# A float32 transformer block with cross-attention, attention and a mixture of experts on one Trainium2 core: rotary products shared by two heads, value products of the second half made early, and the first expert tokens loaded by the router

## The chip, the cores and the metric

The kernel runs on one core of a Trainium2 chip. The metric is the device time of one execution in microseconds (us), as the median of the runs. The engines of the core are named as in the profile: PE (TensorE: matrix products and transposes), PEld (its weight loads), DVE (VectorE), ACT (ScalarE), POOL (GpSimd) and SP (SyncE, which here only issues DMAs). All engines run their own instruction streams and meet through semaphores.

## The reference

For x of 16 x 64 tokens of width 1024 the block computes, each step added to x:

```
q_c = layernorm(x) @ W_dq                      # 1024 tokens x 384
q_nope, q_rope = q_c @ W_uq, rope(q_c @ W_qr)  # 16 heads of 128 and of 64
kv_c = ctx @ W_kvc                             # contexts of 512 rows x 256
score = (q_nope.k_nope + q_rope.k_rope)*scale  # each query sees 9 rows of its context at most
x += softmax(score) @ (kv_c @ W_uv) @ W_o
x += attention(layernorm(x))                   # 16 heads of 64, along the batch
x += experts(layernorm(x))                     # top 6 of 32, hidden 704, and a shared expert
```

## The kernel before

Everything is float32. Where a product must be exact it is split: an operand is copied with rounding to a matrix format (`_hi`, on ACT or POOL), the rest is `value - hi` (`_lo`, on DVE), and three products hi*hi, lo*hi and hi*lo are summed in one PSUM bank. A plain float32 matmul shows in the trace as two matmuls.

The program is a row of stages with a barrier after each. The first part runs twice, for half 0 and half 1 of the batches (8 batches, 512 tokens each): `queries`, `contexts`, `merge`. Then follow `heads` (second attention), `route` (router) and `experts`. The order on each engine is written out by hand.

- `queries`: after the normalised tokens are turned and multiplied with W_dq, a loop goes over 16 heads. Per head PE makes `nope` (9 matmuls of 512 columns into bank 0), the rotary product (9 into bank 1; its 128 rows are the head's 64 and the same 64 with halves swapped, which doubles the work) and the product with W_uk (two times 3, into banks 2 and 3). ACT rounds the nope result (`qn_hi`, L224), rounds the next head's weights (`w_hi`, L215) and copies bank 2 to `qa`; DVE makes `qn_lo` (L186), `w_lo` (L178), multiplies bank 1 with the rotary table into `qr` (L191), and copies bank 3 to `qa` (L195). SP loads 512 KB of weights a head.
- `contexts`: 16 steps. A step makes the rotated keys (`keys`, L625), `scores` (L639, L641), a softmax on DVE with the exponential on ACT, the turned probabilities (L650), and the weighted sum (`weighted`, L660). Between these PE makes 16 matmuls of `latents` (L602) for the step 4 later. In half 0 the last four steps make the first four latents of half 1; in half 1 they make none.
- `merge`: `values` (L807) multiplies each head's 512 columns of `qa` with its 128 KB of W_uv in plain float32, in a ring of 4 banks; then PE waits for all splits of the result (`o_lo`) and multiplies with W_o.
- `route`: SP loads the rows, POOL stores the normalised rows to `xn3` in DRAM, then DVE runs a long chain of small operations that builds the list of expert items.
- `experts`: items of up to 256 or 320 tokens, the first 8 for the shared expert. Each engine first reads 11 class limits from `bounds` into registers (`class_bounds`, L1640). POOL gathers the tokens of an item by an indirect DMA into `e_x` (L1703); PE turns them (`turn_tokens`, L1952) and multiplies (`gate_up`, L1971, L1973; `down`, L1986 on).

## Time and profile before

| | before |
|---|---|
| runs | 3592.25, 3601.46, 3597.43 us; median 3597.43 |
| profiled execution | 3593.84 us, of which 3592.2 us span |
| PE busy | 3314.1 us (92%), mean granted clock 0.952 |
| DVE, ACT, POOL busy | 2174.8, 1601.2, 758.6 us |
| first load of head weights, half 0 | at 30.5 us |
| last addition of merge, half 1 | at 1108.9 us |
| first store of route | at 1549.7 us |
| last store of normalised rows in route, issued | at 1702.5 us |
| first load of the class limits in experts | at 1748.3 us |

Busy shares are averages over stages with different limits; a change in one stage is to be read from the rows of that stage. A granted clock of 1.00 is 2.4 GHz, of 0.50 it is 1.2 GHz. The duration of one matmul in the trace includes its way through the array, so the distance from start to start is the price of one in a row of them.

### The profile page before, as it was taken

The page shows a single profiled execution, that of the slowest core. Times are in us where ns is not written, and L with a number is a line of the kernel's source. Part 1 is how long each engine was busy: PE and PEld are TensorE (multiplying, and loading weights), DVE is VectorE, ACT ScalarE, POOL GpSimd, SP SyncE. Part 2 cuts the span into 40 slices and gives each one's busy share as a digit, 9 for nine tenths or more (in the row PEclk, how much of TensorE's full clock was granted, in tenths as well). Part 3 has the DMA queues.
Part 4 walks back from the last instruction along what each step waited for, and adds up shares of the span by engine and source line. Part 5 has one row for each costly group of instructions (what it writes and reads, how often), then busy time and mean ns, then how long its engine had stood idle before and what let it go on. Part 6 is the DMA issues. An engine that isn't in the chain of part 4 may idle for free. (4 is left out here: it accounts for less than half of the span.)

```text
span 3592.2 us, 60087 instructions
## 1 busy us (share of the span) xinstructions
PE 3314.1 (92%) x19590; PEld 2902.8 (81%) x19590; DVE 2174.8 (61%) x3482; ACT 1601.2 (45%) x2926; POOL 758.6 (21%) x884
## 2 busy tenths in 40 slices
PE   7999997799696999989499999999999999999997
PEld 6788776688665999945488888888888999999986
DVE  4466533466434666512677664577777777777777
ACT  3233322233221233321366653555566656666665
POOL 0144200144201322111033321111111111222222
PEclk9999998899598999879699999999999999999998
DMA  2533332333034545343377766577777778888887
GB/s 98 158 119 114 103 118 101 103 120 102 18 126 129 168 145 154 97 155 137 111 224 226 230 209 201 188 240 246 245 245 241 246 249 249 260 271 266 261 286 262
DMA packets 228984, 648.40 MB, mean 181 GB/s; under 512 B 26416, under 2 KB 78032, under 8 KB 228848
## 3 DMA queue, kind: packets, MB, share of 16 engines
q1 hardware_dynamic: 192608, 532.16, 44.0%
q0 software_dynamic: 34128, 110.29, 12.6%
q10 hardware_dynamic: 2112, 4.19, 0.3%
q8 instruction: 79, 1.29, 0.1%
q14 instruction: 57, 0.47, 0.0%
HBM read 575.71 MB, written 70.93 MB: 180 GB/s over the span
## 5 line engine op out<-in xcount | busy, mean ns | idle before, releaser
L1971 PE MATMUL bank<-e_xT,e_gu_hi 128*128 128x512 f32 (+8 forms) x3344 | 710.2, 354 | 8.2 <-DVE e_xT L1792 4.5
L1782 DVE TENSOR_TENSOR e_gu_lo<-raw,e_gu_hi 128x1024 fp32r<-128x1024 f32 x446 | 537.0, 1224 | 131.9 <-ACT e_gu_hi L1870 127.5
L1971 PEld LDWEIGHTS bank<-e_xT,e_gu_hi 128*128 128x128 f32 x3344 | 563.6, 189 | 55.3 <-issue 5.8
L1870 ACT ACTIVATE e_gu_hi<-raw 128x1024 fp32r<-128x1024 f32 x446 | 462.4, 1053 | 123.1 <-DMA raw<-in_e_w 70.3
L1973 PEld LDWEIGHTS bank<-e_xT,e_gu_lo 128*128 128x128 f32 x3344 | 436.2, 191 | 14.5
L1973 PE MATMUL bank<-e_xT,e_gu_lo 128*128 128x256 f32 (+8 forms) x3344 | 440.6, 274 | 0.0
L1782 DVE TENSOR_TENSOR e_dn_lo<-raw,e_dn_hi 128x1024 fp32r<-128x1024 f32 x240 | 294.2, 1226 | 101.4 <-ACT e_dn_hi L1870 95.6
L1986 PE MATMUL bank<-e_dn_hi,e_hT 128*128 128x512 f32 (+1 forms) x780 | 317.4, 407 | 10.0 <-POOL e_wcol L1708 7.9
L1988 PE MATMUL bank<-e_dn_hi,e_hT 128*128 128x512 f32 (+1 forms) x780 | 309.5, 397 | 0.0
L1987 PE MATMUL bank<-e_dn_lo,e_hT 128*128 128x512 f32 (+1 forms) x780 | 309.1, 396 | 0.0
L1870 ACT ACTIVATE e_dn_hi<-raw 128x1024 fp32r<-128x1024 f32 x240 | 252.6, 1052 | 37.8 <-DMA raw<-in_e_w 24.4
L602 PE MATMUL bank<-a_wkvc,a_cT 128*128 128x256 f32 x1024 | 240.4, 385 | 1.9 <-DVEq L99 1.9
L1730 POOL DMA_INDIRECT out<-e_y,e_sidx x78 | 134.4, 1723 | 428.7 <-DMA out<-e_y,e_sidx 209.6
L602 PEld LDWEIGHTS bank<-a_wkvc,a_cT 128*128 128x128 f32 x1024 | 190.7, 192 | 25.2 <-issue 2.3
L934 POOL CAST h_w_hi<-h_raw 128x1024 fp32r<-128x1024 f32 x96 | 105.8, 1103 | 431.1 <-PE bank L1136 253.9
L1708 POOL COPY e_gidx<-e_tab 128x1 int32 x88 | 49.7, 569 | 630.4 <-PE bank L1952 578.8
L1986 PEld LDWEIGHTS bank<-e_dn_hi,e_hT 128*128 128x128 f32 (+1 forms) x780 | 147.1, 189 | 40.5 <-DVE e_dn_lo L1782 5.3
L1988 PEld LDWEIGHTS bank<-e_dn_hi,e_hT 128*128 128x128 f32 (+1 forms) x780 | 146.8, 188 | 35.8
L1987 PEld LDWEIGHTS bank<-e_dn_lo,e_hT 128*128 128x128 f32 (+1 forms) x780 | 147.4, 189 | 30.3
L1884 ACT ACTIVATE e_gl<-bank 128x256 f32<-128x256 f32 (+8 forms) x228 | 77.9, 342 | 204.5 <-PE bank L1973 204.4
L433 POOL TENSOR_TENSOR c_gap<-c_jbig,c_late 128x288 f32<-128x288 f32 x32 | 21.6, 674 | 658.2 <-DVE c_late L463 438.7
L428 POOL DMA_INDIRECT c_kvg<-tmp_kvr,c_gidx x128 | 132.8, 1038 | 57.9 <-issue 31.5
(312 smaller groups left out, 6230.5 us busy)
## 6 DMA issues: line engine op xcount, KB each, us to landing
raw<-in_e_w SPq DMA_DIRECT2D x686, 512.0 KB, 4.3
h_raw<-in_heads_w SPq DMA_DIRECT2D x96, 512.0 KB, 3.8
a_cT<-in_ctxT SPq DMA_DIRECT2D x32, 1024.0 KB, 6.5
q_hw<-in_head_w SPq DMA_DIRECT2D x32, 512.0 KB, 3.5
m_raw<-in_wo SPq DMA_DIRECT2D x64, 256.0 KB, 2.6
tmp_kvr<-c_row SPq DMA_DIRECT2D x32, 384.0 KB, 7.1
q_x<-in_x SPq DMA_DIRECT2D x8, 512.0 KB, 3.5
m_wv<-in_head_v SPq DMA_DIRECT2D x32, 128.0 KB, 2.0
```

Source lines behind the costliest of these rows:

```text
L428: g.indirect_dma_start(kvg[k][:, m, :], None, kvr[k // 2][:, :], bass.IndirectOffsetOnAxis(ap=gidx[:, k, m:m + 1], axis=0)).then_inc(g_in[ ...
L602: mm = pe.matmul(ps[LAT[i]][:, t * KVC:(t + 1) * KVC], cT[i][:, k, t * P:(t + 1) * P], wkvc[:, k, :], start=(k == 0), stop=(k == KC - 1))
L934: g.tensor_copy(w[j % HRING][0][:], raw[j % HRING][:]).then_inc(s.w_hi, 1)
L1730: q.indirect_dma_start(d.out[:, :], bass.IndirectOffsetOnAxis(ap=sidx[0:rows_in(m), m:m + 1], axis=0), y[0:rows_in(m), m, :], None, comput ...
L1782: v.tensor_tensor(w_at(j)[1][:], raw_at(j)[:], w_at(j)[0][:], ALU.subtract).then_inc(s.w_lo, 1)
L1870: act.activation(w_at(j)[0][:], raw_at(j)[:], ACT.Copy).then_inc(s.w_hi, 1)
L1884: act.activation(gl[:, 0:n], ps[2 * (c % 2)][:, BLK:BLK + n], ACT.Copy).then_inc(s.g_half, 1)
L1971: pe.matmul(out[:, :, 0:n], w[0][:, k, :], xT[:, k, :, 0:n], start=(k == 0), stop=False)
L1973: mm = pe.matmul(out[:, 0, 0:n], w[1][:, k, :], xT[:, k, 0, 0:n], start=False, stop=(k == KC - 1))
L1986: pe.matmul(acc, hT[:, c, 0, cols], w[0][:, of_n], start=(c == 0), stop=False)
L1987: pe.matmul(acc, hT[:, c, 0, cols], w[1][:, of_n], start=False, stop=False)
L1988: pe.matmul(acc, hT[:, c, 1, cols], w[0][:, of_n], start=False, stop=False)
```

## The change

1. `queries` works on pairs of heads. One rotary product of 9 matmuls makes the 64 rows of both heads; the swap of halves is done by DVE, which now writes each head's `qr` in three multiplications (`turn`: 64, 32 and 32 rows). The weights of a pair come as 1024 and 640 columns instead of twice 1024, split in three pieces (768, 256, 640). The results `nope` and `qa` have banks of their own for both heads; the copies to `qa` are all on ACT. The rotary table is 64 KB instead of 256 KB.
2. In half 1, the last four steps of `contexts` make the values of the first 6 batches (384 columns), 4 heads a step, from `qa`, which is final for them; ACT copies them to `qr`. `merge` of half 1 then multiplies 128 columns a head and splits the early part out of `qr`. `merge` writes its sum over `x`, so that `y` is gone, and its W_o product waits for the split of each head in turn, in both halves.
3. `route` loads the first 256 rows of `xn3` on SP after the last store, ahead of the first expert weights; the first item needs no gather. PE reads the class limits after it has turned the first tokens, POOL after the gather of the second item, and SP, DVE and ACT only after the last shared item.

```diff
+EARLY_B = (UNITS - SLOTS) // 2
...
-        hw = [sb(f"hw{i}", [P, 1024]) for i in range(2)]
-        w = [pair(f"w{i}", [P, 1024]) for i in range(2)]
-        qn = pair("qn", [P, HT])
-        hw_in = (s.hw_in0, s.hw_in1)
+        UK, WIDTH = (2 * QC, QC), (2 * QC + KVC, QC + KVC)
+        hw = [sb(f"hw{i}", [P, WIDTH[i]]) for i in range(2)]
+        w = [pair(f"w{i}", [P, WIDTH[i]]) for i in range(2)]
+        qn = [pair(f"qn{i}", [P, HT]) for i in range(2)]
+        hw_in, hw_free = (s.hw_in0, s.hw_in1), (s.hw_free0, s.hw_free1)
+        NOPE, TURNED, QA, PAIRS = (0, 6), 1, ((2, 3), (4, 5)), XH // 2
...
+                def split(side, cols, count):
+
+                    v.wait_ge(s.w_hi, count)
+                    v.tensor_tensor(w[side][1][:, cols], hw[side][:, cols], w[side][0][:, cols], ALU.subtract).then_inc(s.w_lo, 1)
+
+                def release(side, count):
+
+                    v.wait_ge(s.w_lo, count)
+                    v.sem_inc(hw_free[side], 1)
+
+                def split_qn(side, count):
+
+                    v.wait_ge(s.qn_hi, count)
+                    v.tensor_tensor(qn[side][1][:], ps[NOPE[side]][:], qn[side][0][:], ALU.subtract).then_inc(s.qn_lo, 1)
+
+                def turn(p, side):
+
+                    first = side * R
+                    for to, at_row, n, k in ((0, 0, R, 0), (R, R // 2, R // 2, 1), (R + R // 2, 0, R // 2, 1)):
+                        rows = slice(first + at_row, first + at_row + n)
+                        op = v.tensor_tensor(qr[to:to + n, :, at(2 * p + side), :].rearrange("p b h q -> p b (h q)"),
+                                             ps[TURNED][rows, :].rearrange("p (b q) -> p b q", q=LQ),
+                                             cst.rope_q[rows, k, :].unsqueeze(1).broadcast_to([n, HALF_B, LQ]), ALU.mult)
+                    return op
+
+                split(0, slice(0, UK[0]), 1)
+                split(0, slice(UK[0], WIDTH[0]), 2)
+                release(0, 2)
+                split(1, slice(0, WIDTH[1]), 3)
+                release(1, 3)
+
+                def body(p, follows):
+                    split_qn(0, 2 * p + 1)
+                    v.wait_ge(s.rope_done, p + 1)
+                    turn(p, 0)
                     if follows:
...
+                        split(0, slice(0, UK[0]), 3 * p + 4)
+                    split_qn(1, 2 * p + 2)
+                    turn(p, 1).then_inc(s.rope_free, 1)
+                    if follows:
+                        split(0, slice(UK[0], WIDTH[0]), 3 * p + 5)
+                        release(0, 3 * p + 5)
+                        split(1, slice(0, WIDTH[1]), 3 * p + 6)
+                        release(1, 3 * p + 6)
+
+                each_pair(v, body)
...
+                def take(p, side):
+
+                    for c in range(CC):
+                        act.wait_ge(s.qa_done, 4 * p + 2 * side + c + 1)
+                        act.activation(qa[:, c, :, at(2 * p + side), :].rearrange("p b h q -> p b (h q)"),
+                                       ps[QA[side][c]][:].rearrange("p (b q) -> p b q", q=LQ), ACT.Copy).then_inc(s.qa_free, 1)
...
+                def body(p, follows):
+                    round_qn(p, 0)
                     if follows:
...
+                        act.wait_ge(s.rope_done, p + 1)
+                        split(0, slice(0, UK[0]), p * 16 + 32)
+                    round_qn(p, 1)
+                    take(p, 0)
+                    if follows:
+                        act.wait_ge(s.qa_done, 4 * p + 2)
+                        split(0, slice(UK[0], WIDTH[0]), p * 16 + 32)
+                    take(p, 1)
+                    if follows:
+                        act.wait_ge(s.qa_done, 4 * p + 4)
+                        split(1, slice(0, WIDTH[1]), p * 16 + 32)
+
+                each_pair(act, body)
...
+                def body(p, follows):
                     qc = [[z[:, m, :] for z in qcT] for m in range(QCC)]
...
+                    part = lambda side, first, n: [[z[:, first + m * P:first + (m + 1) * P] for z in w[side]] for m in range(n)]
+
+                    def nope(side):
+                        product(ps[NOPE[side]][:], part(side, 0, QCC), qc).then_inc(s.nope_done, 1)
+
+                    def to_latents(side):
+                        pe.wait_ge(s.qn_lo, 2 * p + side + 2)
+                        for c in range(CC):
+                            product(ps[QA[side][c]][:], part(side, UK[side] + c * P, 1), [[z[:] for z in qn[side]]]).then_inc(s.qa_done, 1)
+
+                    pe.wait_ge(s.w_lo, 3 * p + 1)
+                    pe.wait_ge(s.qn_lo, 2 * p + 1)
+                    nope(0)
+                    pe.wait_ge(s.rope_free, p + 1)
+                    product(ps[TURNED][:], part(0, QC, QCC), qc).then_inc(s.rope_done, 1)
+                    pe.wait_ge(s.w_lo, 3 * p + 3)
+                    nope(1)
+                    pe.wait_ge(s.qa_free, 4 * p + 1)
+                    to_latents(0)
+                    to_latents(1)
...
+        early = last == UNITS
+        v_in = (s.v_in0, s.v_in1, s.v_in2, s.v_in3)
+        wv = [sb(f"wv{i}", [P, CC * P]) for i in range(SLOTS if early else 0)]
...
+                if early:
+                    for h in range(XH):
+                        if h >= SLOTS:
+                            sp.wait_ge(s.v_done, h - SLOTS + 1)
+                        sp.dma_start(wv[h % SLOTS][:], d.head_v[h]).then_inc(v_in[h % SLOTS], 16)
...
+                def take_values(h):
+
+                    act.wait_ge(s.v_done, h + 1)
+                    act.activation(qr[:, 0:EARLY_B, h, :], ps[LAT[h % 2]][:, 0:EARLY_B * LQ].rearrange("p (b q) -> p b q", q=LQ), ACT.Copy)\
+                        .then_inc(s.v_taken, 1)
+
                 def step(u, b, k, latents, gathers, follows):
                     act.wait_ge(s.kr_raw, u + 1)
                     act.activation(k2[:, 0], kr[:], ACT.Copy).then_inc(s.kr_hi, 1)
+                    if early and not latents:
+                        for h in range(4 * k, 4 * k + 2):
+                            take_values(h)
                     act.wait_ge(s.shifted, u + 1)
                     act.activation(sc[:], sc[:], ACT.Exp).then_inc(s.exp_done, 1)
+                    if early and not latents:
+                        for h in range(4 * k + 2, 4 * k + 4):
+                            take_values(h)
...
+                def values(h):
+
+                    pe.wait_ge(v_in[h % SLOTS], (h // SLOTS + 1) * 16)
+                    if h >= 2:
+                        pe.wait_ge(s.v_taken, h - 1)
+                    for c in range(CC):
+                        mm = pe.matmul(ps[LAT[h % 2]][:, 0:EARLY_B * LQ], wv[h % SLOTS][:, c * P:(c + 1) * P], qa[:, c, 0:EARLY_B, h, :],
+                                       start=(c == 0), stop=(c == CC - 1))
+                    mm.then_inc(s.v_done, 1)
...
+                    elif early:
+                        pe.wait_ge(s.out_taken, 2 * u + 2)
+                        pe.wait_ge(s.lat_taken, last + 2)
+                        for h in range(4 * k, 4 * k + 2):
+                            values(h)
                     scores(u)
                     if more:
                         latents(u + 4, k % 2, range(5, 14))
+                    elif early:
+                        for h in range(4 * k + 2, 4 * k + 4):
+                            values(h)
...
-        y = sb("y", [P, TILES, D])
+        DONE_B = EARLY_B if half else 0
+        late = slice(DONE_B * LQ, HT)
+        soon = slice(0, DONE_B * LQ)
...
+                    part = lambda k, cols: oT[k][:, at(h), cols].rearrange("p h m -> p (h m)")
+                    if DONE_B:
+                        v.wait_ge(s.e_hi, h + 1)
+                        v.tensor_tensor(part(1, soon).rearrange("p (b q) -> p b q", q=LQ),
+                                        qr[:, 0:DONE_B, at(h), :].rearrange("p b h q -> p b (h q)"),
+                                        part(0, soon).rearrange("p (b q) -> p b q", q=LQ), ALU.subtract)
                     v.wait_ge(s.o_hi, h + 1)
-                    v.tensor_tensor(oT[1][:, at(h), :].rearrange("p h m -> p (h m)"), ps[4 + i][:],
-                                    oT[0][:, at(h), :].rearrange("p h m -> p (h m)"), ALU.subtract).then_inc(s.o_lo, 1)
+                    v.tensor_tensor(part(1, late), ps[4 + i][:, late], part(0, late), ALU.subtract).then_inc(s.o_lo, 1)
...
+                    part = lambda cols: oT[0][:, at(h), cols].rearrange("p h m -> p (h m)")
+                    if DONE_B:
+                        act.activation(part(soon).rearrange("p (b q) -> p b q", q=LQ),
+                                       qr[:, 0:DONE_B, at(h), :].rearrange("p b h q -> p b (h q)"), ACT.Copy).then_inc(s.e_hi, 1)
                     act.wait_ge(s.o_done, h + 1)
                     act.sem_inc(s.wv_free, 1)
-                    act.activation(oT[0][:, at(h), :].rearrange("p h m -> p (h m)"), ps[4 + i][:], ACT.Copy)\
-                        .then_inc(s.o_hi, 1)
+                    act.activation(part(late), ps[4 + i][:, late], ACT.Copy).then_inc(s.o_hi, 1)
...
-                pe.wait_ge(s.o_lo, XH + RING)
                 for n in range(2):
                     for h in range(XH):
+                        if n == 0:
+                            pe.wait_ge(s.o_lo, RING + h + 1)
...
+                sp.wait_ge(s.x3_st, TT * 16)
+                for m in range(2):
+                    sp.dma_start(first_x[:, m, :], d.xn3[m * P:(m + 1) * P, :]).then_inc(first_in, 16)
...
-        def each_item(engine, body, at_class, first=0):
+        def each_item(engine, body, at_class=None, first=0):
...
+            at_class = at_class or class_bounds(engine)
...
-                gather(0)
+                after(0)
                 at_class = class_bounds(q)
-                after(0)
...
-                        pe.wait_ge(s.x_in, i * 32 + 32)
+                        if isinstance(i, int) and i == 0:
+                            pe.wait_ge(first_in, 32)
+                        else:
+                            pe.wait_ge(s.x_in, i * 32)
...
                 turn_tokens(0, 0)
                 turn_tokens(0, 1)
+                at_class = class_bounds(pe)
...
+    o["head_wa"] = c(np.concatenate([uq[0::2], qr, uk[0::2]], 2))
+    o["head_wb"] = c(np.concatenate([uq[1::2], uk[1::2]], 2))
```

The first place is DVE in the loop of `queries`. Before, for one head (names: `q_w` the weights, `q_qn` the nope result, `a_qr` and `a_qa` what `contexts` reads):

```order
L186 TENSOR_TENSOR q_qn_lo<-bank,q_qn_hi 128x512
L177 REGISTER_ALU
L178 TENSOR_TENSOR q_w_lo<-q_hw,q_w_hi 128x1024
L191 ISA
L191 TENSOR_TENSOR a_qr<-bank,a_rope_q 128x8x64
L194 ISA
L195 ISA
L195 COPY a_qa<-bank 128x8x64
```

After, the first head of a pair and the start of the second:

```order
L190 TENSOR_TENSOR q_qn_lo<-bank,q_qn_hi 128x512
L210 REGISTER_ALU
L197 ISA
L197 TENSOR_TENSOR a_qr<-bank,a_rope_q 64x8x64
L197 ISA
L197 TENSOR_TENSOR a_qr<-bank,a_rope_q 32x8x64
L197 ISA
L197 TENSOR_TENSOR a_qr<-bank,a_rope_q 32x8x64
L179 ISA
L180 TENSOR_TENSOR q_w_lo<-q_hw,q_w_hi 128x768
L189 REGISTER_ALU
L190 TENSOR_TENSOR q_qn_lo<-bank,q_qn_hi 128x512
```

Instead of one multiplication and one copy a head there are three multiplications, and they stand ahead of the weight split and of the second head's `qn_lo`.

The second place is PE at the start of one of the last four steps of `contexts` in half 1. Before, the scores (L639) follow on the keys (L625):

```order
L625 MATMUL bank<-c_kT,c_wkr_hi 128x288
L625 MATMUL bank<-c_kT,c_wkr_lo 128x288
L625 MATMUL bank<-c_kT,c_wkr_hi 128x288 x2
L625 MATMUL bank<-c_kT,c_wkr_lo 128x288
L625 MATMUL bank<-c_kT,c_wkr_hi 128x288
L639 MATMUL bank<-c_kT,c_qs_hi 128x144 x2
```

After (the keys are L708, the scores L722):

```order
L708 MATMUL bank<-c_kT,c_wkr_hi 128x288
L708 MATMUL bank<-c_kT,c_wkr_lo 128x288
L708 MATMUL bank<-c_kT,c_wkr_hi 128x288 x2
L708 MATMUL bank<-c_kT,c_wkr_lo 128x288
L708 MATMUL bank<-c_kT,c_wkr_hi 128x288
L686 MATMUL bank<-a_qa,c_wv 128x384 x4
L722 MATMUL bank<-c_kT,c_qs_hi 128x144 x2
```

The values of two heads (`c_wv`, two matmuls a head) stand between; the same row stands once more between the scores and the turned probabilities.

The third place is PE at the start of `experts`. Before, the last of 11 loads of `bounds`, the turned tokens, and the first product:

```order
L1640 TENSOR_LOAD bounds
L1640 ISA x2
L1640 TENSOR_LOAD bounds
L1640 ISA x2
L1952 MATMUL bank<-ident,e_x 128x128 x16
L1645 UNCONDITIONAL_BRANCH
L1645 ISA
L1960 ISA
L1971 MATMUL bank<-e_xT,e_gu_hi 128x512 x8
```

After (11 such loads follow in all):

```order
L1412 UNCONDITIONAL_BRANCH
L2042 UNCONDITIONAL_BRANCH
L2056 MATMUL bank<-ident,e_x 128x128 x16
L1745 TENSOR_LOAD bounds
L1745 ISA x2
L1745 TENSOR_LOAD bounds
```

The turned tokens now stand ahead of the loads, the first product still behind them.

## Rows read from the trace of the kernel before

**Rows 1.** Busy time by stretch, whole core (window, us, engines, PEclk, DMA share, GB/s)
```profile
51.00:137.00 86.00, 86.00 (x381) 71.21 (x380) 49.20 (x62) 32.82 (x46) 0.00 (x0) 1.00 0.38 122
884.00:899.00 15.00, 14.16 (x100) 12.52 (x99) 10.51 (x22) 4.87 (x11) 6.79 (x9) 1.00 0.15 41
920.00:942.00 22.00, 14.75 (x72) 13.96 (x72) 10.96 (x22) 4.80 (x10) 6.79 (x9) 0.50 0.07 21
989.00:1021.00 32.00, 30.48 (x64) 13.16 (x64) 13.14 (x20) 11.52 (x20) 0.00 (x0) 0.91 0.50 158
```

**Rows 2.** Timeline, one head of the queries' loop (start, us, engine, line, op)
```profile
79.97 0.84 PE L259 MATMUL bank<-q_qcT_hi,q_w_hi 128*128 128x512 f32 x3
80.16 0.60 ACT L224 ACTIVATE q_qn_hi<-bank 128x512 fp32r<-128x512 f32 x1 [2.02 <-PE bank L259]
...
83.22 0.69 DVE L191 TENSOR_TENSOR a_qr<-bank,a_rope_q 128x512 f32 x1 [0.25 <-DVE q_w_lo L178]
83.83 0.68 DVE L195 COPY a_qa<-bank 128x512 f32 x1
...
85.41 0.84 PE L259 MATMUL bank<-q_qcT_hi,q_w_hi 128*128 128x512 f32 x3
```

**Rows 3.** Groups by shape: a weight split on DVE
```profile
L178 DVE TENSOR_TENSOR q_w_lo<-q_hw,q_w_hi 128x1024 fp32r<-128x1024 f32 x32 | 39.2, 1226 | 7.7 <-ACT q_w_hi L215 7.7
```

**Rows 4.** Timeline, DVE in a step of contexts
```profile
901.07 0.45 DVE L492 TENSOR_TENSOR c_kr<-c_rp 64x288 f32<-64x288 f32 x1
901.53 0.45 DVE L493 TENSOR_TENSOR c_kr<-c_rp 64x288 f32<-64x288 f32 x1
```

**Rows 5.** Timeline, SP at the start
```profile
0.92 0.40 SPq L2032 DMA_DIRECT2D ident<-in_ident  x1
3.21 0.34 SPq L2049 DMA_DIRECT2D a_rope_q<-in_rope_q  x1
...
6.19 0.33 SPq L150 DMA_DIRECT2D q_x<-in_x  x1
```

**Rows 6.** Timeline of PE, contexts of half 1: a step's keys, and its parts
```profile
883.42 0.35 PE L625 MATMUL bank<-c_kT,c_wkr_hi 128*128 128x288 f32 x1
...
899.06 0.35 PE L625 MATMUL bank<-c_kT,c_wkr_hi 128*128 128x288 f32 x1
...
942.06 0.55 PE L625 MATMUL bank<-c_kT,c_wkr_hi 128*128 128x288 f32 x1
...
946.78 0.68 PE L639 MATMUL bank<-c_kT,c_qs_hi 128*128 128x144 f32 x2 [2.98 <-issue]
...
963.76 0.55 PE L625 MATMUL bank<-c_kT,c_wkr_hi 128*128 128x288 f32 x1
```

**Rows 7.** Waits, last four steps of contexts, half 1 (total, times, longest)
```profile
PE bank L650 <- DVE c_sc L518: 15.5, 4, 4.2
```

**Rows 8.** Timeline of PE, the two merges
```profile
458.51 0.50 PE L819 MATMUL bank<-m_w_hi,m_oT_hi 128*128 128x512 f32 x1 [1.50 <-DVE m_oT_lo L747]
...
989.21 30.48 PE L807 MATMUL bank<-a_qa,m_wv 128*128 x64 [3.97 <-DMA m_wv<-in_head_v]
...
1021.19 0.49 PE L819 MATMUL bank<-m_w_hi,m_oT_hi 128*128 128x512 f32 x1 [1.50 <-DVE m_oT_lo L747]
```

**Rows 9.** Timeline of PE, plain float32 matmuls of 128 columns
```profile
26.88 5.62 PE L249 MATMUL bank<-q_xT,q_wdq 128*128 128x128 f32 x48 [1.27 <-ACT q_xT L209]
```

**Rows 10.** The page's DMA issues (KB each, us to landing)
```profile
m_wv<-in_head_v SPq DMA_DIRECT2D x32, 128.0 KB, 2.0
```

**Rows 11.** The loads of the class limits on PE's queue (ns, first and last start)
```profile
L1640 PEldq TENSOR_LOAD <-bounds x11: 293/301/489, 1748.4 to 1755.1; - x11
```

**Rows 12.** Timeline, the start of experts
```profile
1760.30 3.67 PE L1952 MATMUL bank<-ident,e_x 128*128 128x128 f32 x16 [20.94 <-DMA e_x<-tmp_xn,e_gidx]
...
1765.47 3.78 PE L1971 MATMUL bank<-e_xT,e_gu_hi 128*128 128x512 f32 x8 [1.50 <-DVE e_xT L1792]
```

**Rows 13.** Timeline, ACT where the first item behind the shared ones starts
```profile
2167.78 0.44 ACT L1895 ACTIVATE e_sg<-bank 128x320 f32<-128x320 f32 x1 [4.62 <-PE bank L1966]
```

135 lines of the change are left out of this document (49 added, 86 removed).

## Prediction

> **What bounds the kernel now.** I read the page first: PE is busy 92% of the span, so a microsecond is won only where PE loses work or waits. Then the busy time by stretch, for the three stages that the change touches [rows 1]: in the queries' loop PE is busy all 86 of 86 us at a clock of 1.00. In contexts of half 1 it is busy 14.16 of 15 us at 1.00 as long as latents are made, and 14.75 of 22 at 0.50 in the last four steps, which make none. In merge of half 1 it is busy 30.48 of 32. Last the timelines and waits of each place. The reader is to see two kinds of gain: matmuls that leave a stretch where PE is the bound, and four slow steps that are slow because PE had little to do.
>
> **1. Queries.** PE starts one head at 79.97 and the next part that corresponds at 85.41 [rows 2]: 5.44 us for 24 matmuls, 0.2267 each, 10.88 a pair. A pair now has 39 matmuls: 9 nope, 9 rotary, 9 nope, 4 times 3. That is 8.84 us, 2.04 less, if nothing new is waited for. But DVE does more. The rotary group ends 18 x 0.2267 = 4.08 us after the pair's start and is seen 0.19 later (PE went on at 79.97, ACT began at 80.16 [rows 2]), at 4.27. Then DVE makes three multiplications. Each has 512 columns, as L191 with its 0.69 us [rows 2]; that it covers 64 or 32 rows instead of 128 saves nothing: L492 with 64 rows takes 0.45 for 288 columns [rows 4], which is where the line through 0.69 for 512 and 1.23 for 1024 columns of 128 rows [rows 2, 3] ends up. Do they overlap as L191 and L195, which start 0.61 apart for 0.69 long [rows 2]? The nearest row says no: L492 writes rows 0 to 63, L493 rows 64 to 127, and they start 0.46 apart for 0.45 long [rows 4]; the three pieces of `turn` also change rows each time. So 3 x 0.70 = 2.10.
>
> The Trainium skill says the same, in "VectorE: DVE Perf Modes", section "Two Vector instructions with no wait between them": an instruction whose inputs or output start in another group of 32 partitions than the last one's is held until all earlier ones are finished. By this rule, the spacing is 0.70, and by the overlap seen at L191 it would be 0.61; the trace agrees with the rule at L492.
>
> After them stands the split of 768 columns: between 0.69 for 512 and 1.23 for 1024 [rows 2, 3], 0.96, with the next start 0.08 earlier, 0.88. Then `qn_lo` of the second head, 0.69, and 0.05 for the semaphores: 4.27 + 2.10 + 0.88 + 0.69 + 0.05 = 7.99. PE would want that result after 33 matmuls, at 7.48. So it waits 0.51 a pair and the period is 9.35, 1.53 less than before; eight pairs give 12.3, and 0.3 more because the last has no split: 12.6. DVE's whole work of a pair, six multiplications 4.2, two `qn_lo` 1.3, three splits with two waits for its own end 2.7, is 8.2 of 9.35, so DVE is not the bound. ACT has six roundings or copies of 0.60 [rows 2] and three splits, some 5.6 us. The loop also starts 0.3 earlier (its first weight piece is 768 columns), and the table is 64 KB as `ident`: SP goes on 2.29 us after issuing that and 2.98 after the old table [rows 5], 0.7. Together 13.6 a half, **27.2 us** for both. Ends of the range: PE never waits, 17.3 a half; DVE is the bound at 10 us a pair, 8 a half.
>
> **2. Contexts of half 1.** A step with latents takes 899.06 - 883.42 = 15.64, one of the last four 963.76 - 942.06 = 21.70, and the two from 899.06 to 942.06 take 21.5 each [rows 6]. The slow steps have fewer matmuls, but at half the clock [rows 1], and PE stands still 2.98 between keys and scores [rows 6] and 15.5/4 = 3.9 ahead of the turned probabilities [rows 7]. Four heads of values fill these: 64 matmuls of merge took 30.48 us [rows 8], at most 0.476 each; 384 of 512 columns make it 0.357, four a head 1.43, two heads 2.9. So each pair of heads fits its gap, and PE has nearly as much to do as with latents. I take the step of 15.64: 4 x 5.9 = 23.6 won, less 0.7 because the first values wait for a load of 128 KB that is issued only after the last store and needs 2.0 us to land [rows 10]: **22.9 us**. What hides the added ACT copies is its idle time ahead of the exponential. Ends: 15 (the clock needs a while to come back) and 25.
>
> **3. Merge.** In half 1 the stretch from the first value to the first W_o matmul is 1021.19 - 989.21 = 32.0 [rows 8]. Now a head has 4 matmuls of 128 columns, 5.62/48 = 0.117 each [rows 9], 0.47. The ring of four then decides: load 2.0 [rows 10], matmuls 0.47, 0.19 to be seen, 0.25 of hand-over make 2.9 for four heads, 0.72 a head; DVE's two splits (384 and 128 columns, 0.48 and 0.21 by the two lengths of rows 2 and 3) come to 0.69, just below. Sixteen heads: 11.5, and 0.3 for the first round; the wait of 1.50 at the end [rows 8] is gone. One more for a clock that may start low: 12.8, so **19.2 us** less. In half 0 only the 1.50 goes [rows 8]: **1.5 us**. Writing over `x` costs nothing: each half of it is stored after its own sum. Ends: 16 and 22 for both.
>
> **4. Experts.** The stage starts at 1748.4. PE's tokens came at 1760.30 and the first product at 1765.47, 5.17 later [rows 12]. The tokens now lie ready, so turning ends at 1753.6; but the 11 loads of limits, 0.67 apart from 1748.4 to 1755.1 [rows 11], 7.4 in all, now stand behind the turning. They can begin between 1750 (PE's queue ran ahead of its array) and 1752.1 (after the 3.67 of rows 12), and end between 1757.4 and 1759.5. I take 1758: **7.5 us**. If the loads hid wholly it would be 11.9. The weights keep up: four pieces lie ready, and ACT and DVE now start at once. The loads on SP, DVE and ACT move to where the ninth item starts. ACT has 4.62 us idle there [rows 13], so its 6 to 7 us make it some 2 late, while PE has four products ahead of it before it needs a bank back, each over 2 us (the first part of the first took 3.78 [rows 12], at a low clock). Cost nothing; without that cover up to 7. The first expert weights are loaded later, but from the last store of normalised rows, issued at 1702.5 (table of the profile), to 1748 there are 45 us for 3 MB.
>
> **Sum.** 27.2 + 22.9 + 19.2 + 1.5 + 7.5 = 78.3. From the profiled execution, 3593.84, this leaves 3515.5. The median shown is 3.6 above that execution, so I forecast **3519 us**.
>
> **The rivals.** *The clock stays low in the last four steps* (for it: it is 0.50 there now and pauses of 0.5 and 1.5 us would remain a step; against: at 0.50 the values take 5.1 us a gap, which leaves PE no pause at all, and steps with latents hold 1.00 [rows 1]). Then each step is 21.5 + (5.1 - 3.0) + (5.1 - 3.9) = 24.8, 13 us slower in all instead of 22.9 faster: 3519 + 36 = 3555. Chance 0.09.
>
> The Trainium skill speaks for this one: "TensorE: Matmul & The Clock Gate", section "A second HAM failure mode: psum-queue depth-cycling", tells of a kernel whose clock swings because of many short pauses between groups. The steps with latents have such pauses too and show 1.00, so here the trace is against it.
>
> *The class limits are paid again*: 11 loads on three engines at the ninth item stall PE for the 7 us that were won, 3526 to 3533; for it, all three stand at once; against, the slack above. Chance 0.06. *All ends at their good side* (no waits in queries, loads hidden): 34.6 + 25 + 22 + 11.9 = 93.5, 3504. Chance 0.07. *Slower*: the multiplications from one group of rows of PSUM to another of SBUF cost far more than any row shows. There are 96; at 0.70 DVE has 1.1 us of room a pair, so at 0.70 + (78.3 / 16 + 1.1) / 6 = 1.70 us each the whole gain is gone. The nearest rows (0.45 for 288 columns across row groups [rows 4]) are on the line of the others, so 0.01. *It does not do what it says*, because the early values wait for their loads in each step and come too late: steps stay at 21.5, 3542. Chance 0.03.
>
> **How the numbers follow.** The forecast itself, all five terms inside their ends, gets 0.74. The terms' ends do not fall together; low side about 3503, high side 3519 + 11 (queries) + 8 (contexts) if two go wrong. The range 3503 to 3538 leaves out the low clock, the late values and the slower case, 0.13, and some of the unknown. A measurement of this kernel tells 0.3%, 11 us, from no change. Every case but one is faster by more: faster 0.98, same 0.01, slower 0.01.
>
> **What would show it.** In the queries a pair every 9.35 us, with PE waiting once a pair for DVE's `qn_lo`, about 0.5; 8.84 or 10 would say that the multiplications are priced wrongly. In contexts the last four steps 15.6 apart at a clock near 1.00, no wait for the loads but the first. In merge of half 1 some 13 us from the first value to the first W_o matmul. In experts the first product some 10 us after the stage starts, with the loads of the limits as its last wait, and no gap of PE at the ninth item. The forecast is wrong if the clock falls in those four steps, or if DVE's row pieces cost other than 0.70.

## The result and the profile after

The changed kernel takes 3537.78 us (median of 4 runs, 3534.26 to 3542.69) against 3597.99 before: ratio 0.9835, 95% interval 0.9817 to 0.9853. That is 60 us faster, with 78 forecast, at the edge of the range. The profiled executions are 3593.84 and 3536.63, spans 3592.2 and 3535.0, so 57.2 us are to be found between them.

First the gain is put down to stages, by what TensorE starts in both traces. Each cell is a distance between two such starts or ends.

| stretch | before | after | gain | forecast |
|---|---|---|---|---|
| start to the end of the queries' loop, half 0 | 137.93 | 126.13 | 11.8 | 13.6 |
| to the first W_o matmul of merge, half 0 | 320.58 | 319.21 | 1.4 | 1.5 |
| to the end of the queries' loop, half 1 | 228.46 | 216.89 | 11.6 | 13.6 |
| to the end of contexts, half 1 | 298.27 | 289.39 | 8.9 | 22.9 |
| to the first W_o matmul, half 1 | 35.95 | 20.79 | 15.2 | 19.2 |
| to the start of experts | 727.21 | 723.39 | 3.8 | 0 |
| to the first product of experts | 17.07 | 7.86 | 9.2 | 7.5 |
| to the end | 1826.73 | 1831.34 | -4.6 | 0 |

The two lines without a forecast can't be told from scatter: in the fourteen kernels below, nearly all of which differ from this one only elsewhere, the sixth stretch takes 723 to 728 us and the last one 1826 to 1833, and the kernel before lies within both. The forecast gains add up to 78.3, the measured ones to 57.2. Of the 21 us that are missing, contexts lack 14.0, merge of half 1 lacks 4.0 and the queries lack 3.8, while experts gave 1.7 more.

Busy time by stretch, changed kernel: the queries' loop, contexts' four steps without latents, the values of merge (window, us, engines, granted clock, DMA share, GB/s; compare [rows 1]):
```profile
49.50:126.00 76.50, 73.25 (x312) 57.85 (x312) 59.40 (x87) 40.53 (x68) 0.00 (x0) 1.00 0.38 119
873.00:894.00 21.00, 17.02 (x96) 13.28 (x95) 11.12 (x24) 6.85 (x15) 8.99 (x11) 0.85 0.35 100
894.00:914.00 20.00, 17.68 (x90) 14.58 (x90) 10.76 (x22) 6.27 (x14) 7.14 (x10) 0.76 0.20 55
914.00:934.00 20.00, 18.00 (x91) 14.59 (x91) 10.44 (x22) 7.00 (x16) 2.56 (x4) 0.76 0.10 27
934.00:952.00 18.00, 15.28 (x72) 11.92 (x70) 7.50 (x17) 5.00 (x10) 0.00 (x0) 0.78 0.00 1
955.00:973.00 18.00, 13.13 (x67) 11.41 (x68) 11.01 (x28) 10.91 (x30) 0.00 (x0) 0.78 0.65 184
```
In the four steps the clock is neither 0.50, as before, nor 1.00, as forecast: 0.76 to 0.85. TensorE's timeline shows where it goes. L708 are a step's keys, L675 the latents (here the nine matmuls behind the scores), L686 the early values, L733 the turned probabilities, L698 the turned contexts, L743 the weighted sums:
```profile
858.36 0.35 PE L708 MATMUL bank<-c_kT,c_wkr_hi 128*128 128x288 f32 x1
...
865.05 4.09 PE L675 MATMUL bank<-a_wkvc,a_cT 128*128 128x256 f32 x18
...
873.99 0.35 PE L708 MATMUL bank<-c_kT,c_wkr_hi 128*128 128x288 f32 x1
...
876.97 4.51 PE L686 MATMUL bank<-a_qa,c_wv 128*128 128x384 f32 x8 [1.98 <-DMA c_wv<-in_head_v]
...
883.96 2.79 PE L686 MATMUL bank<-a_qa,c_wv 128*128 128x384 f32 x8
...
888.01 0.63 PE L733 MATMUL bank<-ident,c_sc 128*72 128x128 f32 x4 [1.27 <-DVE c_sc L579]
...
888.48 0.92 PE L698 MATMUL bank<-ident,c_kvg 72*128 72x72 f32 x12
...
890.14 0.30 PE L743 MATMUL bank<-c_pT_hi,c_kg_hi 72*128 72x128 f32 x1 [0.74 <-DVE c_pT_lo L589]
...
894.33 0.55 PE L708 MATMUL bank<-c_kT,c_wkr_hi 128*128 128x288 f32 x1
...
913.81 0.55 PE L708 MATMUL bank<-c_kT,c_wkr_hi 128*128 128x288 f32 x1
...
933.07 0.55 PE L708 MATMUL bank<-c_kT,c_wkr_hi 128*128 128x288 f32 x1
```
The last step with latents takes 15.63 us (858.36 to 873.99), then come 20.3, 19.5 and 19.3. Behind the scores the latents had 4.09 us of matmuls, two heads of values have 2.79; the difference is the pause that opens there. Two pauses are left in each of the first three steps: 1.3 to 1.6 us ahead of the turned probabilities, 0.74 ahead of the weighted sums. The fourth, which has no contexts to turn, has 0.85 and 1.50. Behind them the clock falls to its lower level, 0.50: weighted sums that take 2.86 us with latents take 4.4 to 5.4, a matmul of keys 0.55 instead of 0.35, the first two heads of values 3.2 to 4.5 instead of 2.79. Then it is 1.00 again for the scores and the next two heads, until the next pair of pauses.

In the queries, rows of one pair on ScalarE, VectorE and TensorE (compare [rows 2]):
```profile
80.66 0.60 ACT L244 ACTIVATE q_qn_hi<-bank 128x512 fp32r<-128x512 f32 x1 [0.74 <-PE bank L302]
...
82.81 2.08 DVE L197 TENSOR_TENSOR a_qr<-bank,a_rope_q 64x512 f32 x3 [0.83 <-PE bank L302]
83.29 0.85 ACT L239 ACTIVATE q_w_hi<-q_hw 128x768 fp32r<-128x768 f32 x1 [2.03 <-DMA q_hw<-in_head_wa]
84.74 0.60 ACT L244 ACTIVATE q_qn_hi<-bank 128x512 fp32r<-128x512 f32 x1 [0.61 <-PE bank L302]
...
84.91 0.96 DVE L180 TENSOR_TENSOR q_w_lo<-q_hw,q_w_hi 128x768 fp32r<-128x768 f32 x1
85.78 0.68 DVE L190 TENSOR_TENSOR q_qn_lo<-bank,q_qn_hi 128x512 fp32r<-128x512 f32 x1
...
86.52 0.50 PE L302 MATMUL bank<-q_qn_hi,q_w_hi 128*128 128x512 f32 x1 [0.46 <-DVE q_qn_lo L190]
...
88.01 0.39 PE L302 MATMUL bank<-q_qcT_hi,q_w_hi 128*128 128x512 f32 x1
```
The pair that began at 78.40 ends at 88.01: 9.61, forecast 9.35. The three multiplications take 2.08 to 2.11, forecast 2.10.

In merge of half 1, SyncE's queue (SPq) and the values (compare [rows 8]):
```profile
953.33 1.75 SPq L821 DMA_DIRECT2D m_wv<-in_head_v  x4
...
955.13 1.86 SPq L826 DMA_DIRECT2D m_raw<-in_wo  x4
955.65 3.78 PE L908 MATMUL bank<-a_qa,m_wv 128*128 x16 [4.03 <-DMA m_wv<-in_head_v]
...
957.33 12.74 SPq L821 DMA_DIRECT2D m_wv<-in_head_v  x12
...
962.27 0.71 PE L908 MATMUL bank<-a_qa,m_wv 128*128 x4 [2.84 <-DMA m_wv<-in_head_v]
...
972.41 0.47 PE L921 MATMUL bank<-m_w_hi,m_oT_hi 128*128 128x512 f32 x1
```
VectorE's two splits of a head (L842 the early 384 columns, L846 the other 128), and the busy time while the first four heads are made:
```profile
958.92 0.55 DVE L842 TENSOR_TENSOR m_oT_lo<-a_qr,m_oT_hi  x1
...
959.38 0.28 DVE L846 TENSOR_TENSOR m_oT_lo<-bank,m_oT_hi 128x128 f32 x1
```
```profile
955.65:959.40 3.75, 3.75 (x16) 3.49 (x16) 1.45 (x5) 2.00 (x6) 0.00 (x0) 0.50 0.89 255
```
The fifth head's load is issued at 957.33, behind four W_o pieces, and used 4.9 us later. Values to W_o take 16.8 us, forecast 12.8, before 32.0.

In experts, first the limits' loads, then the timeline (compare [rows 11, 12]):
```profile
L1745 PEldq TENSOR_LOAD <-bounds x11: 293/301/484, 1695.9 to 1702.7; - x11
```
```profile
1695.80 3.65 PE L2056 MATMUL bank<-ident,e_x 128*128 128x128 f32 x16 [8.98 <-PEq L100]
...
1700.11 0.69 DVE L1895 TENSOR_TENSOR e_xT<-bank,e_xT 128x512 fp32r<-128x512 f32 x1 [0.16 <-ACT e_xT L1980]
...
1703.66 1.64 PE L2075 MATMUL bank<-e_xT,e_gu_hi 128*128 128x512 f32 x3 [4.22 <-DVE e_gu_lo L1885]
...
2103.11 2.61 PE L2070 MATMUL bank<-e_xT,e_gu_hi 128*128 128x320 f32 x16 [1.22 <-DVE e_xT L1895]
```
The loads begin beside the turning, and the last of them starts at 1702.7, 1 us ahead of the product. The row of the product names VectorE's split (L1885), but that one was done at 1698.1 and the turned tokens (L1895) at 1700.8, so the loads of the limits are the last wait, as forecast. At the ninth item, where three engines now load the limits, TensorE waits 1.22 us; at that place before, 1.23.

### The profile page after: what moved, and what is told of

Its sections match the earlier page's. It is cut to its first block, busy times and chain, and to the rows that moved or that the text cites. A ratio compares the mean times of both kernels' runs of the same rounds, so it can differ in the third digit from the quotient of the medians.

```text
span 3535.0 us, 60242 instructions
## 1 busy us (share of the span) xinstructions
PE 3278.2 (93%) x19510; PEld 2872.3 (81%) x19510; DVE 2194.1 (62%) x3546; ACT 1626.6 (46%) x3006; POOL 759.1 (21%) x880
## 3 DMA queue, kind: packets, MB, share of 16 engines
q0 software_dynamic: 33840, 109.24, 12.8%
## 4 chain that ended last, share of the span: by engine, by line
PE 46%; DMA 3%; issue 1%; DVE 1%; ACT 0%; POOL 0%; POOLq 0%; SPq 0%; DVEq 0%; ACTq 0%
PE bank L2075 16%; PE bank L2077 9%; PE bank L2090 5%; PE bank L2092 5%; PE bank L2091 5%; PE bank L2070 2%; PE bank L2056 2%; DMA raw<-in_e_w 2%; PE bank L2095 1%; PE bank L2094 1%; DMA out<-e_y,e_sidx 1%; DVE e_gu_lo L1885 0%; ACT e_gu_hi L1972 0%; DVE e_dn_lo L1885 0%; POOL tmp_slots L1868 0%
## 5 line engine op out<-in xcount | busy, mean ns | idle before, releaser
L1885 DVE TENSOR_TENSOR e_gu_lo<-raw,e_gu_hi 128x1024 fp32r<-128x1024 f32 x446 | 537.7, 1225 | 131.2 <-ACT e_gu_hi L1972 126.0
L2075 PEld LDWEIGHTS bank<-e_xT,e_gu_hi 128*128 128x128 f32 x3344 | 564.2, 189 | 57.2 <-DVE e_gu_lo L1885 7.3
L1885 DVE TENSOR_TENSOR e_dn_lo<-raw,e_dn_hi 128x1024 fp32r<-128x1024 f32 x240 | 294.1, 1225 | 99.0 <-ACT e_dn_hi L1972 93.0
L675 PE MATMUL bank<-a_wkvc,a_cT 128*128 128x256 f32 x1024 | 240.9, 385 | 1.8 <-ACTq L601 1.8
L675 PEld LDWEIGHTS bank<-a_wkvc,a_cT 128*128 128x128 f32 x1024 | 190.9, 193 | 25.2 <-issue 2.2
```

The lines of the kernel that those rows point to most:

```text
L675: mm = pe.matmul(ps[LAT[i]][:, t * KVC:(t + 1) * KVC], cT[i][:, k, t * P:(t + 1) * P], wkvc[:, k, :], start=(k == 0), stop=(k == KC - 1))
L1885: v.tensor_tensor(w_at(j)[1][:], raw_at(j)[:], w_at(j)[0][:], ALU.subtract).then_inc(s.w_lo, 1)
L2075: pe.matmul(out[:, :, 0:n], w[0][:, k, :], xT[:, k, :, 0:n], start=(k == 0), stop=False)
```

## Experiments

All kernels are edits of the changed one. Ratios are to the kernel before, in runs on the same chip; from one group of runs to another the kernel before took 3590.5 to 3598.0, so small differences between two edits are read from the stretches of the traces and not from the times.

**no_early**: without the early values.
```
-        early = last == UNITS
+        early = False
-        DONE_B = EARLY_B if half else 0
+        DONE_B = 0
```


> The changed kernel without its early values: contexts of half 1 and merge of half 1 work as before the change, the rest as changed. What the prediction priced at 22.9 + 19.2 us is taken out. By the prediction this kernel would be 42 us slower than the changed one (3537.8 + 42 = 3580). By the two traces, set against each other stage by stage, the contexts' last four steps and the merge gave only 8.6 + 15.2 = 23.8 us, which gives 3561.6. If it is nearer to 3580, something that the early values cost elsewhere (the clock at a later stage, the longer life of the rotary tile) was missed.

Measured 3559.88, ratio 0.9901 (0.9881 to 0.9921), 22.1 above the changed kernel. The reading stage by stage holds, and no cost of the early values elsewhere is seen. Here the four steps and what follows to the end of contexts take 86.1 us, as before the change, against 77.6.

**fill_both**: matmuls that nobody reads, in both pauses.
```
+ def fill(bank, n):
+     for _ in range(n):
+         pe.matmul(ps[bank][:, 0:KVC], cT[0][:, 0, 0:P], wkvc[:, 0, :], start=True, stop=True)
  ... scores(u) ...
-     values(h)
+     values(h, 3 if h % 2 == 0 else 0)      # fill(bank, 3) ahead of its own matmuls
  ... turn_gathered(u + 1, k + 1) ...
+     pe.wait_ge(s.v_taken, 4 * k + 4)
+     fill(LAT[0], 2)
  weighted(u)
```


> The changed kernel, with matmuls that nobody reads in two pauses of TensorE in each of the last four steps of contexts of half 1: three (1.36 us at 0.454 each) after the scores, where it stands still 1.26 to 1.58 us ahead of the turned probabilities, and two (0.9 us) where it stands still 0.74 us ahead of the weighted sums. Theory A: these two pauses let the granted clock fall (0.74 to 0.84 in these steps), and the fall costs 4.3 us a step. Then the clock holds near 1.00, the steps are 15.7 apart, and the time is 3537.8 - 17 = 3521. Theory B: the clock falls because of what runs there (the matmuls of the values, 384 columns by four passes, in place of latents), or because it has not come back from something earlier. Then the extra work changes nothing or adds up to 5 us: 3538 to 3543, clock still 0.75.

Measured 3525.56, ratio 0.9808 (0.9788 to 0.9829): 12.2 us faster by adding work. The interval of this ratio overlaps that of the changed kernel (0.9817 to 0.9853), but the trace leaves no doubt: the stretch to the end of contexts in half 1 takes 278.3 us, against 289.4 in the changed kernel and 288.8 to 295.9 in the four kernels below that leave these four steps alone. The busy time of its four steps:
```profile
873.00:894.00 21.00, 18.84 (x114) 14.94 (x113) 11.29 (x24) 7.73 (x17) 8.81 (x11) 0.92 0.34 97
894.00:910.00 16.00, 15.41 (x99) 12.11 (x97) 10.76 (x22) 6.38 (x15) 7.21 (x10) 1.00 0.21 63
910.00:926.00 16.00, 15.71 (x99) 12.35 (x99) 10.72 (x23) 6.80 (x15) 2.83 (x5) 1.00 0.15 44
926.00:942.00 16.00, 13.60 (x78) 10.24 (x76) 7.22 (x17) 4.84 (x10) 0.00 (x0) 1.00 0.00 1
```
From the second step on the clock is 1.00, and the steps take 15.9 and 15.6. Theory A (the two pauses let the clock fall) holds. The first takes 19.0, with the wait for the load in it.

**one_three**: the same work spread one and three.
```
- for h in range(4 * k, 4 * k + 2): values(h)          # ahead of the scores
+ for h in range(4 * k, 4 * k + 1): values(h)
- for h in range(4 * k + 2, 4 * k + 4): values(h)      # behind them
+ for h in range(4 * k + 1, 4 * k + 4): values(h)
```


> The changed kernel with the four heads of values of a step spread one and three instead of two and two: one between keys and scores, three between scores and turned probabilities. The work is the same, and so is the sum of the pauses, about 2.5 us a step, but they lie elsewhere: some 1.7 us ahead of the scores, none ahead of the turned probabilities, 0.74 ahead of the weighted sums. If the two pauses that follow each other closely (1.3 and 0.74 us, 2.1 apart) are what lets the clock fall, it holds here and the time is about 3522. If only the sum of the idle time over a step counts, nothing changes: 3538, clock 0.75. The steps with latents have one pause of 0.82 ahead of the scores and a clock of 1.00.

Measured 3531.91, ratio 0.9821 (0.9802 to 0.9839), steps of 19.1, 18.3 and 16.3: between the two. Where the pauses lie matters, with nothing added, but the clock still falls: the keys of the second and third step take 0.55.

**fill_scores** and **fill_weighted**: each pause filled alone.

> The changed kernel with only the first of the two pauses of the last four steps filled: three matmuls that nobody reads behind the scores; the 0.74 us ahead of the weighted sums stay. With both filled, steps two to four took 15.9, 15.6 and some 15.6 us instead of 19.5, 19.3 and 20. If it takes both pauses together to let the clock fall, these steps are as short here, and the time is near 3526. If the pause of 0.74 alone does it, they stay at 19 to 20 and the time at 3536 to 3540.

> The changed kernel with only the second of the two pauses filled: two matmuls that nobody reads ahead of the weighted sums; the 1.3 to 1.6 us ahead of the turned probabilities stay. If it takes both pauses together, the steps two to four take 15.7 to 16 us and the time is near 3526. If the longer pause alone lets the clock fall, they stay at 19 to 20 us and the time at 3536 to 3540.

fill_scores: 3528.89, ratio 0.9820 (0.9803 to 0.9836), steps 19.3, 16.8, 17.3. fill_weighted: 3522.23, ratio 0.9795 (0.9775 to 0.9815), steps 19.5, 15.9, 15.6. The second step of fill_weighted (L739 the turned probabilities, L704 the turned contexts, L683 the filler):
```profile
904.37 0.63 PE L739 MATMUL bank<-ident,c_sc 128*72 128x128 f32 x4 [1.58 <-DVE c_sc L579]
...
904.84 0.92 PE L704 MATMUL bank<-ident,c_kvg 72*128 72x72 f32 x12
...
905.60 1.08 PE L683 MATMUL bank<-a_wkvc,a_cT 128*128 128x256 f32 x4
```
```profile
893.00:909.00 16.00, 14.13 (x94) 11.02 (x92) 10.76 (x22) 6.16 (x14) 7.23 (x10) 1.00 0.23 63
909.00:925.00 16.00, 14.45 (x96) 11.33 (x95) 10.44 (x22) 6.18 (x15) 3.62 (x6) 1.00 0.16 47
```
TensorE stands still 1.58 us and the clock stays at 1.00. So the longer pause alone does no harm, and 0.9 us of matmuls ahead of the weighted sums bring all that both fillers bring: the stretch to the end of contexts takes 278.3 us in both. With the longer pause filled instead (fill_scores) it takes 281.3, 8 us less than in the changed kernel, and the clock falls in part (0.86 to 0.94). The full loss takes both pauses. With the short one alone some of it remains.

**moved_latents** and **one_pause**: the converse, in steps whose clock was 1.00.
```
  one step:      ahead of scores   behind them    ahead of weighted sums
  changed        range(0, 5)       range(5, 14)   range(14, 16)
  moved_latents  range(0, 9)       range(9, 16)   -
  one_pause      range(0, 7)       range(7, 14)   range(14, 16)
```


> The converse of the filled pauses, in steps whose clock is 1.00: the changed kernel with the 16 matmuls of latents of a step spread 9 and 7 over the first two places, and none ahead of the weighted sums, instead of 5, 9 and 2. The work is the same, but TensorE now has pauses of about 0.9 us ahead of the turned probabilities and 0.74 us ahead of the weighted sums, in 28 steps, and 1.0 us of matmuls ahead of the scores where 0.8 us was a pause. If such a pair of pauses lets the clock fall, these steps go from 15.64 to 19 or 20 us and the kernel to 3538 + 28 x 4 = 3650. If the clock holds, a step is longer only by the pauses that are not covered, about 1.6 - 0.8 = 0.9 us: 3538 + 25 = 3563, with the clock of these steps still 1.00. Then idle time in a step and not the place of the pauses decides, since a step keeps 14 of 16 us busy.

> The changed kernel with the 16 matmuls of latents of a step spread 7, 7 and 2 instead of 5, 9 and 2. Where they stood 9, 7 and 0 (pauses of 0.92 and 0.65 us), a step took 18.7 us instead of 15.64 and the kernel 3615. Here the pause of 0.9 us ahead of the turned probabilities remains, but none ahead of the weighted sums; the pause of 0.8 us ahead of the scores is closed instead, so that the idle time of a step is what it was. If it takes both pauses together, a step stays at 15.7 us and the kernel at 3538 to 3541. If the one pause ahead of the turned probabilities is enough, a step takes 18.5 us and the kernel 3610.

moved_latents: 3615.37, ratio 1.0066 (1.0040 to 1.0092). It is slower than before the change. It differs from one_pause by two matmuls, moved from ahead of the weighted sums to ahead of the scores, and takes 76 us more. Its 28 steps with latents take 18.0 to 19.1 us instead of 15.6. one_pause: 3539.35, ratio 0.9840 (0.9825 to 0.9856), steps of 15.6. TensorE's pauses in moved_latents, then the busy time of one step of it, in three parts and as a whole, and that of two steps of one_pause:
```profile
821.57 0.63 PE L733 MATMUL bank<-ident,c_sc 128*72 128x128 f32 x4 [0.92 <-DVE c_sc L579]
...
823.61 0.33 PE L743 MATMUL bank<-c_pT_hi,c_kg_hi 72*128 72x128 f32 x1 [0.65 <-DVE c_pT_lo L589]
```
```profile
805.00:810.00 5.00, 5.00 (x26) 4.90 (x26) 1.90 (x4) 2.57 (x4) 2.34 (x3) 0.58 0.65 213
810.00:815.00 5.00, 5.00 (x20) 4.13 (x18) 3.34 (x7) 1.29 (x2) 0.00 (x0) 0.74 0.00 0
815.00:820.00 5.00, 5.00 (x36) 4.72 (x35) 2.23 (x6) 0.34 (x1) 1.35 (x2) 1.00 0.00 0
803.00:822.00 19.00, 17.34 (x96) 15.55 (x95) 10.54 (x22) 5.95 (x12) 6.95 (x9) 0.82 0.29 92
```
```profile
803.00:819.00 16.00, 14.97 (x106) 13.33 (x105) 10.80 (x23) 6.45 (x12) 7.14 (x9) 1.00 0.39 118
819.00:835.00 16.00, 15.08 (x108) 13.54 (x108) 10.54 (x22) 5.16 (x11) 7.14 (x9) 1.00 0.39 118
```
The sum expected for moved_latents, 3650 if the clock fell, was too high: the added matmul time hides the pause ahead of the scores, and a fall costs 3 us a step, not 4.

**two_one_one**: the fourth head of values ahead of the weighted sums, nothing added.

> The changed kernel with its four heads of values of a step spread two, one and one, the last ahead of the weighted sums, and nothing added. The pause ahead of the turned probabilities becomes 1.3 + 1.4 = 2.7 us, the longest of any run, and the one of 0.74 us ahead of the weighted sums is covered by the head's 1.4 us. With idle filler at that last place the steps took 15.9 and 15.6 us with a pause of 1.58 ahead of the turned probabilities. If the pause ahead of the weighted sums is the one that counts, the clock holds here too and steps two to four take 15.7 + 0.7 = 16.3 us: 3537.8 - 12 + 2 = 3528. If the filler helped because it added work, and 2.7 us at a stretch are too long, the steps stay at 19 to 21 us: 3538 to 3542.

Measured 3537.14, ratio 0.9851 (0.9834 to 0.9868), steps 20.9, 19.2, 17.6: no gain. The pause ahead of the turned probabilities is now 2.55 to 2.88 us in the first three steps. In two of them the clock has fallen by its end already: the four turned probabilities take 1.07 us instead of 0.63. In the third it falls just behind them. So covering the last pause is not enough when the first grows to this.

**fill_and_loads**: fill_both, and the first four loads of `head_v` ahead of the last stores.
```
+ if early:
+     for h in range(SLOTS):
+         sp.dma_start(wv[h][:], d.head_v[h]).then_inc(v_in[h], 16)
  for k in range(SLOTS):
      ... store(w, k, True)
```


> The kernel with matmuls in both pauses (it took 3525.6), and besides the first four loads of head_v issued ahead of the stores of the last four steps instead of behind the last one. In the kernel with the filled pauses, steps two to four took 15.9, 15.6 and some 15.6 us, but the first 19.0, with TensorE waiting 2 us for the first load and a lower clock behind that wait. If the wait for the load is what this costs (it, and the fall of the clock after it), the first step becomes 15.7 and the time 3522. If the first step is long because of the change from latents to values itself, nothing moves: 3525.5. The store of a row may come 0.3 to 0.7 later behind the loads, which nothing waits for.

Measured 3521.22, ratio 0.9796 (0.9773 to 0.9819). The first step takes 15.57 instead of 19.0: the wait of 2 us and the clock lost behind it were the whole excess. The stretch to the end of contexts takes 274.9 us, 23.3 less than before the change, where the prediction had 22.9.

**merge_ring**: seven buffers for the values' weights.
```
- wv = [sb(f"wv{i}", [P, CC * P]) for i in range(RING)]
+ wv = [sb(f"wv{i}", [P, CC * P]) for i in range(7)]
- for i in range(RING): load_wv(i, i)      # the four W_o pieces are issued behind
+ for i in range(7): load_wv(i, i)
```


> The changed kernel with seven buffers instead of four for the weights of the values in merge, so that seven loads stand ahead of the four pieces of W_o (256 KB each) in SyncE's queue. In the changed kernel the second round of four waits 2.84 us, from 959.43 to 962.27, for a load that was issued at 957.33, behind those pieces, and landed 4.9 later; the prediction had it landing 2.0 later. If the place in the queue is the cause, the second round starts without a wait and the stretch from the first value to the first W_o matmul goes from 16.8 to about 13.5 us: 3534.5. If the first W_o pieces, which now come 0.5 to 1 us later, or the two splits of VectorE (0.84 us a head) are the next limit, it goes to 14 or 15: 3536.

Measured 3534.02, ratio 0.9838 (0.9810 to 0.9866), too wide for 3 us. By the trace the stretch takes 14.9 instead of 16.8: the wait is not gone but moved, 2.62 us ahead of the eighth head, whose load again stands behind the W_o pieces.

**bounds_first**: SyncE, VectorE, ScalarE and TensorE read the class limits at the start of the stage again.

> The changed kernel with the class limits read again at the start of the experts' stage by SyncE, VectorE, ScalarE and TensorE, ahead of all else; the tokens of the first item still lie ready. It divides the term of 7.5 us (measured 9.2 at the first product) into its two halves. With the limits first, TensorE turns tokens 7.4 us after the stage's start and ScalarE and VectorE split their first piece then; the first product comes 12.6 to 15.3 us after the start instead of 7.9: the kernel is 4.7 to 7.4 us slower, 3542.5 to 3545. If the place of the limits doesn't matter because the splits are late anyway, 3538.

```profile
L1745 PEldq TENSOR_LOAD <-bounds x11: 294/301/488, 1707.2 to 1713.9; - x11
```
```profile
1714.56 3.67 PE L2059 MATMUL bank<-ident,e_x 128*128 128x128 f32 x16 [16.36 <-issue]
...
1719.72 2.12 PE L2078 MATMUL bank<-e_xT,e_gu_hi 128*128 128x512 f32 x8 [1.50 <-DVE e_xT L1896]
```
The first product starts 12.5 us after the limits' first load instead of 7.9: 4.6 us for the place of the limits. The other 4.6 of the 9.2 are the tokens that lie ready (17.07 before the change, 12.5 here). The kernel took 3551.09 (ratio 0.9876, 0.9848 to 0.9904), 13 more than the changed one, and that is more than this edit explains: in the profiled execution its first W_o matmul of half 1 came 7.4 us late, 6.5 of it in contexts of half 1, and the stretch to the start of experts took 4.0 us more, all ahead of anything that was edited. Only the stage's own distance is used here.

**qn_first**: VectorE's order in a pair of heads.
```
+ split_qn(1, 2 * p + 2)
  if follows:
      split(0, slice(0, UK[0]), 3 * p + 4)
- split_qn(1, 2 * p + 2)
```


> The changed kernel with VectorE's order changed at one place of a pair of heads: the low part of the second head's query (0.68 us) ahead of the split of 768 weights (0.96 us), not behind. In the changed kernel's trace a pair takes 9.6 us, and TensorE waits 0.46 (and the restart takes 0.1 more) for this low part. If the order of VectorE is what makes it late, it is ready 0.87 us earlier, as soon as ScalarE has rounded it: the pair takes 9.0 to 9.15, 15 pairs give 6 to 9 us: 3529 to 3532. If the weights that are split later are then what is waited for at the start of the next pair, or the load of the weights (0.33 before they are needed) is the limit, nothing is won: 3537 to 3539.

Measured 3536.32, ratio 0.9829 (0.9807 to 0.9852), no difference that the times can tell. The trace shows pairs of 9.21 to 9.47 us instead of 9.6. The loops of both halves together are 3.7 us shorter. What is late now is ScalarE, which waits 2.9 us for the load of the next weights, splits them and rounds the second head only then.

**best** and **best2**: all of it together, and the same with two, one, one in place of the filler. `best` also puts `round_qn(p, 1)` ahead of ScalarE's split.

> The changed kernel with all that the runs so far point to: both pauses of the last four steps filled and the first four loads of head_v issued early (together measured at 3521.2), seven buffers for the values' weights in merge (the stretch went from 16.8 to 14.9 us), and in the queries' loop VectorE's low part of the second head ahead of its split of weights (a pair went from 9.6 to 9.35 us), now with ScalarE's rounding of that head ahead of its own split of weights too, since in that run ScalarE waited 2.9 us for the load of these weights and rounded the head 0.2 us late. Sum: 3521.2 - 1.8 - 16 x 0.25 = 3515.4, and 16 x 0.15 = 2.4 less if the second edit of the order helps: 3513. If ScalarE's split is then late for the next pair, the queries are no better than before it: 3515 to 3519.

> The same spread of two, one and one without filler, with the first four loads issued early, the seven buffers in merge and the order of the queries' loop that gave a pair in 9.19 us: the kernel of 3518.0 with useful work in place of the filler. If the clock holds, its steps are 0.7 us longer than with filler: 3518 + 3 = 3521. If it falls, 3518 + 12 to 16 = 3530 to 3534.

best: 3518.00 (5 runs, 3513.81 to 3522.60), ratio 0.9784 (0.9770 to 0.9799), faster than both kernels. A pair takes 9.19, the four steps 15.58, 15.91 and 15.58 to the last, the values of merge 13.7. best2: 3523.33, ratio 0.9805 (0.9787 to 0.9824), steps 20.7, 20.6 and 16.9. The time lies near what was expected of a clock that holds (3521), and by the time alone it would pass for that. The trace says otherwise: the keys of the second and third step take 0.55 us, and the stretch to the end of contexts takes 285.9 us, 10.9 more than in best. The clock fell, as in two_one_one. The queries' loops of this execution are 3.0 us shorter than those of best, which hides part of it, and the kernel before ran 4 us faster beside it than beside best. The ratios are 0.2% apart, in favour of best, with intervals that overlap.

## Why the prediction missed, step by step

**Contexts (22.9 forecast, 8.9 measured, outside its ends of 15 and 25): the failed step.** It was: "PE has nearly as much to do as with latents. I take the step of 15.64". The filling itself came as worked out: two heads took 2.79 us (forecast 2.9), and the pause ahead of the scores shrank to nothing. What failed is that "nearly as much to do" was taken to be enough for the clock. The pauses that remain were foreseen ("pauses of 0.5 and 1.5 us would remain a step") and priced at nothing; they measured 0.74 and 1.3 to 1.6 us. Steps with latents are covered at three places, the values covered two, and the pair of pauses that remained let the clock fall once a step. fill_both and moved_latents show this from both sides. The load wait was 1.98 and not 0.7, and it cost 3.4 with the clock behind it. The two together are the whole miss: filling the pauses gave back 11.1 us of this stretch (fill_both) and the early loads another 3.4 (fill_and_loads); with the 8.9 that is a gain of 23.4. The rival of the low clock had the right mechanism, but I argued against it with "at 0.50 the values take 5.1 us a gap, which leaves PE no pause at all". The 5.1 is short: at the lower level one head takes 2.86 us (two_one_one), two take 5.7. That PE then has no pause is so only in a steady state at 0.50, and the kernel isn't in it: the clock comes back while the values run, and then the pauses reopen. So it settles on neither level, and the result lies between the two cases that I priced. That the total came out at the edge of the range is no merit of this term, which missed by more than the 8 us that the range gave it: the other terms missed by less than theirs, and experts gave more. The Trainium skill, "TensorE: Matmul & The Clock Gate", section "A second HAM failure mode: psum-queue depth-cycling", describes such a swing from short pauses between groups. I had set it aside because steps with latents have pauses too and show 1.00; the trace of the changed kernel agrees with it (0.76 to 0.85).

**Merge, half 1 (19.2, measured 15.2).** The ring's load was priced at 2.0 us, from loads with nothing ahead; behind four W_o pieces it took 4.9, and TensorE waited 2.84. merge_ring confirms it in part: 1.8 us came back, and the wait moved. Two more terms were short. The first four heads ran at a granted clock of 0.50 and took 0.94 us each, not 0.47, for which the forecast had 1 us in all. VectorE's two splits take 0.56 and 0.28, 0.84 a head and not 0.69, and the twelve heads behind the wait take 10.1 us, 0.85 each and not 0.72. How the last two share the rest is not shown: in best the clock of this stretch is lower still (0.69 from 934 to 950), and it takes 13.7 us.

**Queries (27.2, measured 23.4).** The mechanism is right: TensorE waits for the low part of the second head, and the multiplications cost 0.70. Two small terms are off: the rotary group is seen 0.31 to 0.33 us after its end, not 0.19, and the six matmuls behind the wait take 1.49, not 1.36, since the first of a restart lasts 0.34. Together 0.26 a pair, 4.2 us in sixteen. qn_first (9.21 to 9.47 a pair) and best (9.19) show that VectorE's and ScalarE's order was a limit: the same work in another order takes less.

**Experts (7.5, measured 9.2).** Right in its kind. The loads began with the turning, not 1.6 to 3.7 us into it, and were the last wait, as forecast. bounds_first divides the gain into 4.6 for the place of the limits and 4.6 for the tokens that lie ready. Nothing is paid again at the ninth item (1.22 against 1.23). Merge of half 0: 1.5 forecast, 1.4 measured.

The rival on the slower side (1.70 us a multiplication) and the early values that come too late are both refuted by the rows above. The three large misses have the same sign, which a range made for two of them did not quite allow for.

**Still open.** Why the pause ahead of the weighted sums weighs more than a longer one ahead of the turned probabilities. No single length orders the runs: counted from the end of the last matmuls of values or latents to the weighted sums, with the 16 transposes in it, the clock falls at 3.4 us (changed kernel) and 3.0 (moved_latents), partly at 2.4 (fill_scores), and holds where a filler or latents end it at 2.8 (fill_weighted) and 2.1 (one_pause). The Trainium skill, "TensorE: Matmul & The Clock Gate", section "Part 4: PE-mode transpose", says that a transpose does not count as busy TensorE in the way of a matmul. By it the two pauses with the transposes between them would act as one. That alone doesn't order the runs either (2.4 us falls in part, 2.8 holds). The fourth step, which has 4 of the 16 transposes, falls too, at 3.0 us in the changed kernel. No run took them all away, so it stays untested.

## What to carry to other kernels

When filler work is meant to hold TensorE's clock, look at every place of the loop that the old filler covered, and compare pause by pause; that the engine has about as much to do is not enough. Where a stretch has lost its filler, matmuls that nobody reads can pay: 0.9 us of them a step, in the right place, gave 11 us back in the stretch itself (the kernel's time fell by 15.6, the rest of which can't be told from scatter). Price a load by what stands ahead of it in its queue when it is issued, not by its size.

## What the chip showed that was not expected

Two matmuls of latents, moved from ahead of the weighted sums to ahead of the scores, made 28 steps 3 us longer each: 3539.4 (one_pause) to 3615.4 (moved_latents). Extra matmuls in four steps made the kernel faster by 9 to 16 us (8 to 11 in the stretch that holds them). A pause of 1.58 us did no harm when the place ahead of the weighted sums was covered, and pauses of 0.92 and 0.65 us on both sides of 1.4 us of transposes did.
